# Windowed attention: values as TensorE weights, probabilities streamed

### What does this kernel compute?

```
attn = einsum('bhnd,bhmd->bhnm', q * SCALE, k) + rpb[rpi] (+ amask if shifted)
attn = softmax(attn, axis=-1)
o = einsum('bhnm,bhmd->bhnd', attn, v).transpose(0, 2, 1, 3).reshape(B_, N, C)
o = o @ proj_w.T + proj_b
x = shortcut + window_reverse(o)
x = x + mlp(layernorm(x))
```

### Which lines change?

The weights of the value matmuls are now the values (128 keys of two heads x 32 columns: 8 channels, a one and 7 zeros for each head), and the transposed probabilities stream, 64 columns a window. The result ps_o is then already transposed: channels on partitions, tokens on columns, with each head's softmax sum in the ninth of its 16 rows. ScalarE copies it to raw; TensorE picks the sums out with a 0/1 matrix (pe_sums); VectorE takes reciprocals (dve_rec); ScalarE repeats each 16 times (act_wide); TensorE transposes these shares (pe_shares, an ordinary matmul with the identity streamed); VectorE multiplies raw by them (dve_ot). The projection's weights are spread to rows of 16 for each head. The old division, transposes and copy (dve_oa, pe_ot, act_ot) go.

```diff
-HV = HD + 1
+HV = 2 * HD
...
-                load(w_proj[0:C, :], V["proj_t"][k])
-                load(w_proj[C:C + 1, :], V["proj_b"][k:k + 1, :])
+                for h in range(NH):
+                    load(w_proj[h * HV:h * HV + HD, :], V["proj_t"][k, h * HD:h * HD + HD])
+                load(w_proj[HD:HD + 1, :], V["proj_b"][k:k + 1, :])
...
             g = group.g
             pe.wait_ge(exp_ready, g * 4 + (p + 1))
             after(pe, pt_ready, g * 4 + (p - 1))
+            if p == 2:
+                after(pe, rec_ready, g)
...
             pe.wait_ge(pt_ready, g * 4 + (p + 1))
             if p == 0:
                 pe.wait_ge(v_ready, g + 1)
-                after(pe, oa_ready, g)
+                after(pe, raw_ready, g)
             for half in range(2):
+                w = 2 * p + half
                 for hp in range(NH // 2):
-                    at = (p * 4 + hp) * 2 * HV
-                    i = nc.tensor.matmul(ps_o[HALF * half:HALF * half + HALF, at:at + 2 * HV],
-                                         probs_t[:, p % 2, hp, HALF * half:HALF * half + HALF],
-                                         v_blk[:, u, 2 * p + half, hp, :], start=True, stop=True)
+                    i = nc.tensor.matmul(ps_o[2 * HV * hp:2 * HV * hp + 2 * HV, w * HALF:w * HALF + HALF],
+                                         v_blk[:, u, w, hp, :],
+                                         probs_t[:, p % 2, hp, HALF * half:HALF * half + HALF], start=True, stop=True)
             i.then_inc(pv_done, 1)
 
-        def pe_ot(pe, group):
+        def pe_sums(pe, group):
             g = group.g
-            pe.wait_ge(oa_ready, g + 1)
+            pe.wait_ge(raw_ready, g + 1)
+            last = isinstance(g, int) and g + 1 == GROUPS
+            pe.wait_ge(pt_ready, GROUPS * 4 if last else (g + 1) * 4 + 1)
+            for p in range(PAIRS):
+                at = p * NH
+                i = nc.tensor.matmul(ps_pt0[:, at:at + NH], raw[:, p * P:(p + 1) * P], pick[:, :], start=True, stop=True)
+            i.then_inc(sums_psum, 1)
+
+        def pe_shares(pe, group):
+
+            g = group.g
+            pe.wait_ge(wide_ready, g + 1)
             after(pe, h_ready, g * 2)
-            pe_transpose(pe, ps_d, oa).then_inc(ot_psum, 1)
+            for p in range(PAIRS):
+                i = nc.tensor.matmul(ps_d[:, p * P:(p + 1) * P], rec_wide[:, p, :], ident[:, :], start=True, stop=True)
+            i.then_inc(share_psum, 1)
...
-        def act_ot(act, group):
+        def act_raw(act, group):
             g = group.g
-            act.wait_ge(ot_psum, g + 1)
-            after(act, proj_psum, g)
-            nc.scalar.copy(ot[0:C, :], ps_d[0:C, :]).then_inc(ot_ready, 1)
+            act.wait_ge(pv_done, g * 4 + 4)
+            after(act, ot_ready, g)
+            nc.scalar.copy(raw[:, :], ps_o[:, :]).then_inc(raw_ready, 1)
+
+        def act_wide(act, group):
+            g = group.g
+            act.wait_ge(rec_ready, g + 1)
+            after(act, share_psum, g)
+            nc.scalar.copy(rec_wide[:, :, :].rearrange("p a (h d) -> p (a h) d", d=HV),
+                           rec[:, :, :].rearrange("p a h -> p (a h)").unsqueeze(2).broadcast_to([P, PAIRS * NH, HV])).then_inc(wide_ready, 1)
...
-        def dve_oa(dve, group):
+        def dve_rec(dve, group):
             g = group.g
-            dve.wait_ge(pv_done, g * 4 + 4)
-            o = ps_o[:, 0:PAIRS * NH * HV].rearrange("p (a v) -> p a v", v=HV)
-            nc.vector.reciprocal(rec[:, :].unsqueeze(2), o[:, :, HD:HV]).then_inc(rec_ready, 1)
-            dve.wait_ge(rec_ready, g + 1)
-            after(dve, ot_psum, g)
-            nc.vector.tensor_tensor(oa[:, :, :].rearrange("p a (h d) -> p (a h) d", d=HD), o[:, :, 0:HD],
-                                    rec[:, :].unsqueeze(2).broadcast_to([P, PAIRS * NH, HD]), ALU.mult).then_inc(oa_ready, 1)
+            dve.wait_ge(sums_psum, g + 1)
+            after(dve, wide_ready, g)
+            nc.vector.reciprocal(rec[:, :, :], ps_pt0[:, 0:PAIRS * NH].rearrange("p (a h) -> p a h", h=NH)).then_inc(rec_ready, 1)
+
+        def dve_ot(dve, group):
+            g = group.g
+            dve.wait_ge(share_psum, g + 1)
+            after(dve, proj_psum, g)
+            nc.vector.tensor_tensor(ot[:, :], raw[:, :], ps_d[:, :], ALU.mult).then_inc(ot_ready, 1)
...
                     do(pe_scores, 0, 2)
                     do(pe_up, -2)
+                    do(pe_sums, -1)
                     do(pe_qk, 1)
                     do(pe_probs_t, 0, 1)
                     do(pe_pv, 0, 0)
...
                     do(pe_scores, 0, 3)
                     do(pe_v, 1)
                     do(pe_probs_t, 0, 2)
-                    do(pe_ot, -1)
+                    do(pe_shares, -1)
                     do(pe_pv, 0, 1)
...
                 def step(do):
+                    do(act_raw, -1)
                     do(act_gelu, -2)
                     do(act_qk, 1)
                     do(act_exp, 0, 2)
                     do(act_pt, 0, 1)
+                    do(act_wide, -1)
 
                     do(act_pt, 0, 2)
-                    do(act_ot, -1)
                     do(act_exp, 0, 3)
...
                     do(dve_shift, 0, 2)
-                    do(dve_oa, -1)
+                    do(dve_rec, -1)
...
                     do(dve_shift, 0, 3)
                     do(dve_v, 1)
+                    do(dve_ot, -1)
                     do(dve_ln1_stats, 2)
```

More of the change, by code:

```diff
@@ L164, in swin_block @@
         row_max = sb("row_max", [P, 2, NH])
-        rec = sb("rec", [P, PAIRS * NH])
-        oa = sb("oa", [P, PAIRS, C])
+        pick = sb("pick", [P, NH])
+        raw = sb("raw", [P, 512])
+        rec = sb("rec", [P, PAIRS, NH])
+        rec_wide = sb("rec_wide", [P, PAIRS, NH * HV])
         ot = sb("ot", [P, 512])
@@ L193, in swin_block @@
         p_psum, pt_ready, pv_done = sem("p_psum"), sem("pt_ready"), sem("pv_done")
-        rec_ready, oa_ready, ot_psum, ot_ready = sem("rec_ready"), sem("oa_ready"), sem("ot_psum"), sem("ot_ready")
+        raw_ready, sums_psum, rec_ready, wide_ready = sem("raw_ready"), sem("sums_psum"), sem("rec_ready"), sem("wide_ready")
+        share_psum, ot_ready = sem("share_psum"), sem("ot_ready")
         proj_psum, x1_ready, t2_psum, xt2_ready = sem("proj_psum"), sem("x1_ready"), sem("t2_psum"), sem("xt2_ready")
@@ L218, in swin_block @@
         with nc.Block() as block:
-            n_loads = 12 if k else 15
+            n_loads = 19 if k else 23
             @block.sync
@@ L266, in _ @@
                 nc.gpsimd.memset(head_mask[:, :], 1.0).then_inc(prep_pe, 1)
-                pool.wait_ge(prep_pe, 4)
+                nc.gpsimd.memset(pick[:, :], 0.0).then_inc(prep_pe, 1)
+                pool.wait_ge(prep_pe, 5)
+                nc.gpsimd.affine_select(out=pick[:, :], in_=pick[:, :], compare_op=ALU.not_equal, fill=1.0,
+                                        base=-HD, pattern=[[-HV, NH]], channel_multiplier=1).then_inc(prep_pe, 1)
                 nc.gpsimd.affine_select(out=ident[:, :], in_=ident[:, :], compare_op=ALU.not_equal, fill=1.0,
@@ L272, in _ @@
                                         base=0, pattern=[[-HD, NH]], channel_multiplier=1).then_inc(prep_pe, 1)
-                pool.wait_ge(prep_pe, 6)
+                pool.wait_ge(prep_pe, 8)
                 nc.gpsimd.affine_select(out=head_mask[:, :], in_=head_mask[:, :], compare_op=ALU.is_ge, fill=0.0,
@@ L292, in _ @@
                 nc.vector.memset(xa[:, :, :, :], 0.0)
-                for t in (xt, ot, xt2):
+                for t in (xt, xt2):
                     nc.vector.memset(t[C:P, :], 1.0)
@@ L303, in _ @@
                     nc.vector.memset(masks[0:HALF, :, :], 0.0).then_inc(prep, 1)
-                    nc.vector.memset(rec[:, :], 0.0).then_inc(prep, 1)
+                    nc.vector.memset(raw[:, :], 0.0).then_inc(prep, 1)
                 dve.wait_ge(prep, 4)
@@ L307, in _ @@
                 nc.vector.memset(v_blk[HALF:P, :, :, :, HV + HD:HV + HD + 1], 1.0)
-                dve.wait_ge(loaded, 16 * (16 if k == 0 else 12))
+                dve.wait_ge(loaded, 16 * n_loads)
                 dve.wait_ge(pe_fold, 1)
@@ L324, in _ @@
             def _(pe):
-                pe.wait_ge(loaded, 16 * (16 if k == 0 else 12))
+                pe.wait_ge(loaded, 16 * n_loads)
                 nc.tensor.matmul(ps_a[0:1, 0:3 * C], norm_b[:, 0:1], w_qkv[0:C, :], start=True, stop=True)
```

### What did one profiled run look like?

One profiled execution on the slowest core, in us unless ns is written; L12 is line 12 of the kernel. 1 busy time (PEld: TensorE's weight loads), 2 busy tenths in 40 slices (PEclk: granted clock), 3 DMA queues, 4 the chain that ended last, 5 costly groups with the idle time before them and its releaser, 6 DMA issues. The chain is left out here.

```text
span 11040.5 us, 240540 instructions
## 1 busy us (share of the span) xinstructions
PE 9099.0 (82%) x81314; PEld 6248.1 (57%) x81314; DVE 6052.6 (55%) x17569; ACT 3577.4 (32%) x6611; POOL 4401.9 (40%) x7166
## 2 busy tenths in 40 slices
PE   7999999987888888885998899799799588999400
PEld 5666666664555555553665566566566366777300
DVE  7888888866666666664333333333333376444322
ACT  4555555544555555552111111111111121222100
POOL 4656555544555555552000110001100176555655
PEclk9999999998999999996999999999999787555555
DMA  0000000000000000000000000000000012445599
GB/s 7 13 12 13 12 12 12 11 15 10 15 15 15 15 15 15 15 15 13 2 2 2 2 2 2 3 2 2 3 2 2 15 48 40 36 35 35 48 49 58
DMA packets 428783, 176.43 MB, mean 16 GB/s; under 512 B 367831, under 2 KB 407451, under 8 KB 428315
## 3 DMA queue, kind: packets, MB, share of 16 engines
q0 software_dynamic: 28928, 29.68, 8.5%
q1 hardware_dynamic: 398716, 139.05, 5.1%
q10 hardware_dynamic: 672, 0.80, 0.0%
HBM read 100.33 MB, written 94.77 MB: 18 GB/s over the span
## 5 line engine op out<-in xcount | busy, mean ns | idle before, releaser
L644 POOL TENSOR_SCALAR k_rows<-kt,head_mask 64x196 f32<-64x196 f32 x3840 | 1692.6, 458 | 1290.5 <-ACT kt L522 1264.2
L569 DVE TENSOR_REDUCE row_max<-bank 128x8 f32<-128x392 f32 x1024 | 576.3, 563 | 971.8 <-PE bank L448 960.2
L532 ACT COPY probs_t<-bank 128x512 f32<-128x512 f32 x1024 | 600.5, 586 | 1406.1 <-PE bank L459 1382.0
L448 PE MATMUL bank<-k_rows,q_rows 128*64 128x392 f32 x3840 | 1002.9, 547 | 4.8 <-POOL k_rows L644 4.5
L472 PE MATMUL bank<-v_blk,probs_t 128*64 128x18 f32 x16384 | 924.8, 214 | 0.7 <-DVE oa L595 0.7
L472 PEld LDWEIGHTS bank<-v_blk,probs_t 128*64 128x64 f32 x16384 | 822.8, 138 | 168.0 <-issue 159.4
L1518 POOL TENSOR_SCALAR f_d_ends<-f_dps,f_cnow 128x64 f32<-128x64 f32 x56 | 24.0, 445 | 1952.5 <-DVE f_dps L1432 1952.5
L368 POOL TENSOR_TENSOR ln_rstd<-ln_var,neghalf 128x4 f32<-128x4 f32 x512 | 519.5, 1015 | 578.9 <-DVE ln_var L345 578.9
L2069 POOL DMA_INDIRECT e_rows<-sorted_rows,e_index x512 | 533.1, 1041 | 436.8 <-DVE e_index L2061 298.4
L459 PE MATMUL bank<-ident,probs 128*128 128x128 f32 x4096 | 636.2, 278 | 62.8 <-ACT probs L526 62.4
L572 DVE TENSOR_TENSOR probs<-bank,row_max 128x392 f32<-128x392 f32 x1024 | 581.9, 568 | 106.5 <-DVE row_max L569 0.5
(11 more groups left out here) (393 smaller groups left out, 18184.2 us busy)
## 6 DMA issues: line engine op xcount, KB each, us to landing
answers<-e_res SPq DMA_DIRECT2D x128, 128.0 KB, 3.9
first<-xo SPq DMA_DIRECT2D x256, 49.0 KB
xa<-shifted_in SPq DMA_DIRECT2D x256, 49.0 KB
second<-xo SPq DMA_DIRECT2D x256, 49.0 KB
r_xg<-x_tokens SPq DMA_DIRECT2D x49, 256.0 KB, 2.8
sorted_rows<-r_packed SPq DMA_DIRECT2D x49, 256.0 KB, 2.1
c_xg<-x_tokens SPq DMA_DIRECT2D x49, 256.0 KB, 21.8
out<-c_res SPq DMA_DIRECT2D x49, 256.0 KB, 15.6
```

What stands on the lines that cost most here:

```text
L448: i = nc.tensor.matmul(ps_s[p % 2][HALF * half:HALF * half + HALF, 0:KEYS], q_rows[:, u, w, :], rows_of(group)[:, u, w, :, :].rearrange("p ...
L532: nc.scalar.copy(probs_t[:, p % 2, :, :].rearrange("p a b -> p (a b)"), ps_pt[p % 2][:, :]).then_inc(pt_ready, 1)
L569: nc.vector.tensor_reduce(row_max[:, p % 2, :], s, AX.X, ALU.max).then_inc(max_ready, 1)
L644: i = nc.gpsimd.tensor_scalar(rows_of(group)[0:C, u, windows, h, :], src_k, head_mask[:, h:h + 1], 1.0, ALU.mult, ALU.mult)
```

### How fast was the old version?

| | |
|---|---|
| time, median of 3 runs | 11,017.24 us (11,014.63 to 11,019.92) |
| profiled execution | 11,042.21 us, span 11,040.5 us |
| the two Swin blocks | about the first 5,100 us of the span |
| busy in 300 to 2000 us (first block) | PE 1,622.26, DVE 1,411.82, ACT 978.88, POOL 1,019.08 us; granted clock 1.00 |
| busy in 3000 to 4500 us (second block) | PE 1,342.71, DVE 970.94, ACT 806.46, POOL 757.92 us; granted clock 0.93 |

### Did it help?

The kernel now needs 9.0% more time.

The changed kernel takes 12,009.02 us, median of 4 runs (11,982.87 to 12,032.73), against 11,017.77 us for the kernel before beside it: 991 us more, a ratio of 1.0899 (95% interval 1.0877 to 1.0922). It is slower, as forecast, but beyond the range.

The account below looks back on a forecast made before the run. It took a loop over VectorE and TensorE to bound each attention step; 0.95 us of sums and 1.8 us before the layer norm make 2.75 us, about 700 us over 256 steps: 11,680 us, range 11,400 to 11,950.

Parts of the forecast that it names:

- The step is a loop over VectorE and TensorE; only what lies on it is paid: Both attention blocks: VectorE from fourth score bank to second layer norm, then TensorE to next fourth score; savings elsewhere do not count.
- The value matmuls may save something, but what is saved off the loop does not count: TensorE's 64 value records a step, 56 ns each: narrower weights may save something, but two groups lie where TensorE waits anyway.
- The sums cost 0.95 us: TensorE, ahead of queries and keys: eight added records with 128x128 weights, about 0.95 us a step.
- 1.8 us more between the exponential and the layer norm: VectorE's layer norm sum starts 3.0 us after the exponential's end, not 1.2 us, behind ScalarE's copies, shares and multiply.
- longer waits lower the granted clock: TensorE in the first block: named as a reason for a higher time, citing 0.93 against 1.00; no size given.
- the rival forecast: Value matmuls, four weight groups side by side, fall from 0.72 to 0.2 us a pair: 0.6 us a step less; chance 0.06.

### Why was the prediction wrong: the loop was right, the clock was left out of the sum?

**The main cause.** The change made each of the 256 attention steps about 4 us longer, 991 us in all, in two ways. First, it put new work and waits on the loop that closes the step, about 2.7 us of it: the sums on TensorE, a copy on ScalarE, and a multiply for which VectorE waits. Second, TensorE's granted clock fell, from 1.00 to 0.91 in the first block and from 0.93 to 0.86 in the second, and the work behind TensorE's long wait took about 1.3 us a step more. Filling that wait with useless matmuls, and nothing else, brought the clock to 0.99 and 0.98 and took 461 us off. This is more than the second part, because the second block already ran at 0.93 before the change.

**"The step is a loop over VectorE and TensorE; only what lies on it is paid": right.** Four useless matmuls of the sums' shape cost the kernel before 297 us ahead of the queries and keys, and nothing (ratio 0.9998) ahead of TensorE's wait at the end of the step. It is the same work in two places, so the amount of work is not what sets the time.

**"The value matmuls may save something, but what is saved off the loop does not count": right in the step that was read.** The first of their four groups now gives way to the next scores after 0.36 us, before after 0.52 us. The time reappears at once: TensorE's wait for the exponential grew from 0.21 to 0.58 us, because ScalarE's copies behind the queries take as long as before. No run changed the value matmuls alone.

**"The sums cost 0.95 us": nearly.** They take 0.81 us from start to start. **"1.8 us more between the exponential and the layer norm": right.** From the transposes behind the exponential to those of the layer norm, the first block's step that was read took 1.78 us longer, the second's 1.82 us (10.72 and 12.54 us). The wait for the copy is real: with TensorE's long wait filled, moving ScalarE's copy of the reciprocals ahead of the queries and keys took another 215 us off, 0.84 us a step, since TensorE's transposes of them then waited for nothing. With the long wait filled and nothing else changed, at a clock of 0.99 beside 1.00 before, the first block's step is 21.35 us against 18.55 us: 2.80 us more, where 2.75 us were summed up.

**What failed: the fall of the clock was named, but stood in the sum at nothing.** The prediction added 2.75 us over 256 steps at the speed of the rows before, which leads to 11,721 us; it forecast 11,680 us and left "longer waits lower the granted clock" as a remark behind the sum, with a range that ended 59 us too low. Measured as the mean of 111 steps of each block, the stretch behind the long wait, from the layer norm's transposes to the queries without the sums, lost 1.2 us a step in the first block (4.30 to 5.53 us) and 1.3 us in the second (4.93 to 6.27 us), about 330 us over 256 steps. The rest of the step grew by 2.8 and 2.7 us, as summed up, with two small errors that cancel by luck: the sums came out 0.14 us cheaper, the chain behind them about as much dearer. So the clock covers the 288 us by which 12,009 us lies over that sum.

Rows to price it were there for the first block. In the kernel before, the second block waits 1.88 us, and then its scores and the MLP's first matmuls take 4.28 us to the queries:

```profile
4034.64 1.22 PE L448 MATMUL bank<-k_rows,q_rows 128*64 128x392 f32 x4
4035.79 3.29 PE L499 MATMUL bank<-xt,w_up 128*128 128x512 f32 x4
4038.92 1.02 PE L430 MATMUL bank<-xt,w_qkv 128*128 128x512 f32 x2
```

The first block, with waits of 0.16 and 0.40 us, took 2.80 us for the same. With a wait of 1.93 us after the change it took 4.27 us in the step that was read, the second block's speed. For the second block no row of the kernel before gave the price: there the layer norm's transposes slowed as well, from 1.03 to 1.89 us.

The Trainium skill says in "TensorE: Matmul & The Clock Gate", section "Loop structure matters more than you think": "Whether your matmuls stay warm is determined by your loop nest" (warm means at the higher clock). The traces here agree: the first block's loop ran at a granted clock of 0.91 with its long wait open and 0.99 with it filled, around the same scores and MLP matmuls.

**What the rival forecast would have needed.** It expected 10,870 us: value matmuls at 0.2 us a pair, side by side in the array, and all the new work hidden. They fell to 0.43 us, and the new work lengthened the loop. That even less than 0.43 us would not have shortened the loop follows from the reading above, but no run shows it.

**What stays open.** How much of the clock's fall is by the longer wait alone was not separated. In the kernel before, four useless matmuls of the sums' shape ahead of the queries lowered the second block's clock from 0.93 to 0.90 with the wait as long as it was, and the same matmuls inside the wait left the clock at 0.93, though they cut the wait from 1.88 to 0.90 us.

That the order on VectorE matters with the clock held near full speed is shown for both blocks: with the multiply behind the layer norm's sums and TensorE's short waits filled, the steps are 19.67 and 19.00 us and the kernel 44 us over the one before; with the multiply ahead of them and the long wait filled, they are 21.35 and 21.41 us. Why in the second block, at a clock of 0.98 both times, moving the multiply saved 2.3 us a step (21.41 to 19.14 us) and not the 1.6 us of VectorE's wait was not separated: the layer norms' last products took 0.44 us on average there and not 0.82 us, and the second one's wait of 0.23 us for GpSimd was gone.

### What carries over to other kernels?

Find the loop that closes the step, by placing the same useless work in two places of the busiest engine's order, before counting what a change adds or saves on that engine. A result that passes over three engines and back costs the handovers in their fixed orders, not the sum of the busy times: here 0.6 us copies and a 0.7 us multiply lengthened the loop by 1.8 us. When a change lengthens TensorE's waits, price the clock from a stretch of the same kernel that already has such waits, and put it into the sum; where none has, widen the range upward.

### What did the runs show of the hardware that was not expected?

- The low clock can come with short waits alone. With VectorE's multiply placed behind the layer norm's sums, the first block had three waits of 0.56, 0.47 and 0.53 us in a step of 22.7 us on average, and hardly any other; the granted clock was 0.83 and in most steps sixteen records of the MLP's second matmuls took 3.68 us instead of 2.00 us, near the ratio of the clock's two levels, 1.2 and 2.4 GHz. Six useless matmuls a step in these waits brought 1.00 and 391 us. But 26 of 111 steps ran at full speed with the same waits, and so did most of the second block (0.98): the waits alone do not say which level is granted, and the runs do not show what does.
- A slow clock can turn the loop around. In a slow step of that run TensorE had become the slower side: VectorE waited 4.25 us for its scores, against 0.23 us in a step with the short waits filled. By its busy time (1577.54 of 1700 us) TensorE then looked almost fully used, though 391 us came back with more work on it.
- More work can lower the clock. With 0.95 us of added matmuls ahead of the queries and the same wait of 1.88 us, the second block's clock fell from 0.93 to 0.90, and the layer norm's transposes took 1.65 us instead of 1.03 us in the steps that were read. Why was not tested.
- Sixteen records with 128x32 weights, in four groups of output partitions, took 0.43 us with 64 columns each; before, with 128x64 weights and 18 columns, 0.72 to 0.90 us. The Trainium skill's "TensorE: Matmul & The Clock Gate", section "Part 3: Packing small matmuls — row/col tiling", says that matmuls whose outputs lie in different groups of 32 partitions run at the same time; the 0.43 us agree with that, though no run here separated it from the shorter weight loads.
